# Moving eight ScalarE casts behind the softmax work of a layer, and renaming the semaphore that GpSimd's weight scaling waits on

## The chip, the cores and the metric

The kernel runs on one core of one Trainium2 chip. The metric is the device time of one execution in microseconds (us). The engines are TensorE (PE in the profile; PEld is its weight load), VectorE (DVE), ScalarE (ACT), GpSimd (POOL) and SyncE (SP), which here only issues DMAs.

## The reference, cut to what matters

The reference is a decoder of four layers over x of shape 8 x 128 x 256 (eight sequences, called n below). Each layer adds an attention part, a cross part and a feed-forward part to x. Three parts in a row matter here:

```python
x = x + _L1_ffn_ref(_layernorm(x), ...)        # L1f: eight small experts
x = x + _L2_attn_ref(_layernorm(x), W_qkv, W_o)  # L2a: 16 heads of 16, ALiBi, causal
x = x + _L2_xattn_ref(_layernorm(x), ctx, ...)   # L2x: fp8-rounded inputs, two attentions
```

L2a is, for each of the eight sequences, `softmax(q k^T / 4 + alibi + causal) v`, then the projection `W_o`. L2x first divides its normed input by per-channel scales and rounds it to fp8, and multiplies by `wq`, `wqx`, `wk`, `wv`; the products with q and k are then layer-normed over each head. The kernel folds the scales into those weights and takes from each weight row the mean over its head, so that the mean of the layer norm needs no work later.

## The kernel before, in words

Each engine has its own instruction list in a fixed order, and the engines meet only at semaphores. A semaphore such as `const_done` or `proj_done` is counted up for the whole program and is shared by all layers; a table per layer says at which count the layer begins (`L2a_start`, `L2x_start`, ...), and every wait is written as that start plus a number. Before L2a, eight instructions have counted `const_done` up (two on GpSimd, lines 1081 and 1083, lines 2338 and 2359 on VectorE, and lines 2395 and 2396 on VectorE, twice each); `L2a_start['const']` is 8.

**GpSimd's list around L2a.** After L1x it builds the ALiBi table (line 1176). Then comes the weight preparation of L2x: `wfs` (line 1197), a tiny product of scales that counts `L2x_factors_done` to 1 and is waited for by GpSimd itself; eight scalings of `w_v2`, `w_k2`, `w_q2`, `w_qx2` (`L2x_scale`, line 1180), and eight centrings (`L2x_centre`, lines 1183 to 1191: a tree of adds over each head, then the mean taken off). Its results are first read by TensorE in L2x (`centred_done`). Behind the preparation in the same list stand the works for L2a: `L2a_norm(n)` (line 1235), which writes the normed row block that TensorE transposes (two for the start, then n = i + 2 in pass i), and in each pass i the two subtractions of the row maximum `L2a_sub(i, 0)` and `L2a_sub(i, 1)` (line 1239), followed by `L2x_rest` (line 1223, i even) or `L2x_lo` (line 1228, i odd).

**The three-part weight of L2x.** The projection weight `w_p2` is split into three bf16 parts, in eight pieces q. For each piece ScalarE casts the raw piece (`L2x_hi(q)`, line 1771), GpSimd takes the cast from the raw piece (`L2x_rest(q)`), ScalarE casts that rest (`L2x_mid(q)`, line 1775) and GpSimd writes the last part (`L2x_lo(q)`). In L2a pass i does `hi` and `rest` of piece i/2 when i is even, `mid` and `lo` of it when i is odd.

**L2a itself** runs nine passes i. In pass i the engines do, each in its own order:

- VectorE: `L2a_bias(i, 0)` (L2894), `L2a_max(i, 0)` (L2900), `L2a_bias(i, 1)`, `L2a_keys(i + 1)` (L2888), `L2a_max(i, 1)`, in pass 7 `L2x_u(0)` (L2859), `L2a_scale(i - 1)` (L2904 and L2908), `L2a_resid(i - 1)` (L2912), in pass 7 `L2x_quantise(0)` and `(1)` (L2867 to L2875).
- TensorE: `L2a_scores(i)` (L4050), `L2a_pTr(i - 1, 1)` (L4058), `L2a_qk(i + 1)` (L4035), `L2a_pv(i - 1)` (L4070, L4074), `L2a_value(i + 1)` (L4041), `L2a_pTr(i, 0)` (L4058), `L2a_uTr(i + 2)` (L4028, i below 6), `L2a_project(i - 1)` (L4080).
- ScalarE: `L2a_pTc(i - 1, 1)` (L1809), `L2a_qTc(i + 1)` (L1791), `L2x_hi` or `L2x_mid`, `L2a_exp(i, 0)` (L1803), `L2a_vc(i + 1)` (L1798), `L2a_pTc(i, 0)`, `L2a_exp(i, 1)`, `L2a_unTc(i + 2)` (L1785, i below 6), in pass 7 `L2x_unT(0)` (L1766).

VectorE starts L2a with statistics and six small memsets; the last of them (line 2921) counts `const_done` up by one, and TensorE waits for that count ahead of its first `L2a_pv`. In pass 1 VectorE computes reciprocals and factors for L2x (lines 2946 to 2950) and counts `L2x_factors_done` to 2; in pass 3 it waits for 2 ahead of `L2x_stats(0)`.

Of the kernel before, what the change touches and what calls it, by code (L numbers as in the profile page):

```python
# [9 lines left out]
ALU = mybir.AluOpType  # L10
# [98 lines left out]
def build_program(nc, dram, out_d):  # L109
# [88 lines left out]
    stack = ExitStack()  # L198
    with stack:
# [3 lines left out]
        def view(memory, start, shape, dtype=F32):  # L203

            n = 1
            for d in shape:
                n *= d
            words = n if dtype in (F32, I32) else n // 2
            v = memory[:, start:start + words]
            if dtype is not F32:  # L210
                v = v.bitcast(dtype)
            if len(shape) > 1:
                names = 'abcd'[:len(shape)]
                v = v.rearrange(f"p ({' '.join(names)}) -> p {' '.join(names)}", **dict(zip(names, shape)))
            return v
# [301 lines left out]
        sq = view(sbuf, 48968, [6, 128])  # L517
# [13 lines left out]
        cat = view(sbuf, 45128, [4, 128])  # L531
# [59 lines left out]
        def L2f_dve_items(g):  # L591
# [98 lines left out]
        L2a_start = {'const': 8, 'factor': 6, 'bn': 32, 'stats': 32, 'lnvar': 12, 'rstd': 12, 'u': 16, 'uT': 4, 'unT': 4, 'qTc': 1, 'kTc': 4, 'v': 4,  # L690
                     'vc': 4, 'score': 4, 'prod': 24, 'max': 8, 'sub': 8, 'exp': 8, 'pT': 8, 'pTc': 8, 'o': 4, 'recip': 4, 'norm': 12, 'proj': 12,
                     'resid': 20}
        L2x_start = {'scaled': 2, 'sums': 4, 'centred': 5, 'bn': 40, 'stats': 40, 'ln': 8, 'factor': 7, 'u': 24, 'uT': 12, 'unT': 12, 'ratio': 4,
                     'clip': 2, 'expo': 4, 'magic': 4, 'sum': 8, 'q': 1, 'k': 8, 'v': 12, 'sq': 12, 'ss': 4, 'lnvar': 14, 'rstd': 14, 'norm': 20,
                     'vc': 12, 'qTc': 9, 'kTc': 12, 'score': 12, 'max': 24, 'exp': 24, 'recip': 12, 'prob': 4, 'pT': 24, 'pTc': 24, 'o': 12,
                     'cat': 7, 'proj': 20, 'resid': 28, 'hi': 5, 'mid': 5, 'lo': 5}
        L2f_start = {'stats': 48, 'ln': 16, 'rstd': 78, 'u': 32, 'uT': 20, 'unT': 20, 'up': 12, 'down': 4, 'q': 65, 'score': 76, 'max': 88,
                     'sub': 24, 'exp': 88, 'mask': 1, 'prod': 40, 'silu': 16, 'sum': 40, 'proj': 84, 'resid': 36}
        L3a_start = {'const': 9, 'bn': 48, 'stats': 64, 'u': 40, 'uT': 28, 'unT': 28, 'q': 73, 'v': 76, 'lnvar': 78, 'rstd': 86, 'norm': 84,
                     'vc': 76, 'qTc': 73, 'kTc': 76, 'score': 84, 'max': 96, 'exp': 96, 'recip': 76, 'pT': 88, 'pTc': 88, 'o': 76, 'cat': 71,  # L700
                     'proj': 92, 'resid': 44, 'sub': 32, 'aoT': 4, 'bias': 8}
        L3f_start = {'const': 10, 'bn': 56, 'stats': 72, 'u': 48, 'uT': 36, 'unT': 36, 'q': 81, 'v': 84, 'ss': 68, 'lnvar': 86, 'rstd': 94, 'vc': 84,
                     'qTc': 81, 'kTc': 84, 'score': 116, 'max': 128, 'exp': 128, 'recip': 92, 'prob': 68, 'pT': 120, 'pTc': 120, 'o': 92, 'cat': 79,
                     'proj': 100, 'resid': 52, 'sub': 64, 'ur': 8, 'xr': 16, 'mod': 4, 'low': 4, 't': 4, 'gate': 12, 'up': 20, 'silu': 144,
                     'prod': 136}
# [11 lines left out]
        const_done = stack.enter_context(nc.semaphore('const_done'))  # L717
# [75 lines left out]
        L1f_matmul_done = stack.enter_context(nc.semaphore('L1f_matmul_done'))  # L793
# [38 lines left out]
        L2x_p1_loaded = stack.enter_context(nc.semaphore('L2x_p1_loaded'))  # L832
        rest_done = stack.enter_context(nc.semaphore('rest_done'))
        L2x_c_loaded = stack.enter_context(nc.semaphore('L2x_c_loaded'))
        L2x_factors_done = stack.enter_context(nc.semaphore('L2x_factors_done'))
        L2x_w_loaded = stack.enter_context(nc.semaphore('L2x_w_loaded'))
        oTc_done = stack.enter_context(nc.semaphore('oTc_done'))
        oq_done = stack.enter_context(nc.semaphore('oq_done'))
# [212 lines left out]
        def _(pool):  # L1051
# [142 lines left out]
                return w.rearrange('p (h d) -> p h d', d=128)  # L1194

            pool.wait_ge(L2x_c_loaded, 64)
            pool.tensor_tensor(wfs[:, :, :], insc[:, :, :], wsc[:, 0:4].unsqueeze(2).to_broadcast([128, 4, 2]), ALU.mult).then_inc(L2x_factors_done, 1)
            pool.wait_ge(L2x_factors_done, 1)
            for c in range(2):
                L2x_scale(c, L2x_heads(w_v2[:, c, :]), wfs[:, 3, c:c + 1])  # L1200
            for c in range(2):
# [172 lines left out]
        def _(act):  # L1374
# [408 lines left out]
            def L2a_unTc(n):  # L1783
                act.wait_ge(uT_done, L2a_start['uT'] + n + 1)
                act.activation(L2a_unT[:, :, :], L2a_front[:, 0:256], ACT.Copy).then_inc(unT_done, 1)  # L1785

            def L2a_qTc(n):
                act.wait_ge(k_done, n + 1)
                if n > 0:
                    act.wait_ge(score_done, L2a_start['score'] + n)  # L1790
                act.activation(L2a_qT[:, :, :], L2a_front[:, 0:256], ACT.Copy).then_inc(qTc_done, 1)  # L1791

            def L2a_vc(n):
                act.wait_ge(v_done, L2a_start['v'] + n + 1)
                if n > 1:
                    act.wait_ge(o_done, L2a_start['o'] + n - 1)
                for e in range(2):
                    last = act.activation(L2a_v[n % 2][:, :, 48 * e:48 * e + 16], L2a_front[:, 0:256].rearrange('p (j e d) -> p j e d', e=2, d=16)[:, :, e, :], ACT.Copy)  # L1798
                last.then_inc(vc_done, 1)

            def L2a_exp(n, a):
                act.wait_ge(sub_done, L2a_start['sub'] + 2 * n + a + 1)
                act.activation(L2a_P[a][:, :, :], L2a_P[a][:, :, :], ACT.Exp, scale=0.25).then_inc(exp_done, 1)  # L1803

            def L2a_pTc(n, a):
                act.wait_ge(pT_done, L2a_start['pT'] + 2 * n + a + 1)
# [11 lines left out]
            for i in range(9):  # L1818
                if i > 0:
                    L2a_pTc(i - 1, 1)  # L1820
                if i < 7:
                    L2a_qTc(i + 1)
                if i % 2 == 0:
                    if i == 0:
                        act.wait_ge(L1f_matmul_done, 138)
                    L2x_hi(i // 2)
                else:
                    L2x_mid(i // 2)
                if i < 8:
                    L2a_exp(i, 0)  # L1830
                if i < 7:
                    L2a_vc(i + 1)
                if i < 8:
                    L2a_pTc(i, 0)
                    L2a_exp(i, 1)
                if i < 6:
                    L2a_unTc(i + 2)
                if i == 5:
                    L2x_factor(0)
                if i == 7:  # L1840
                    act.wait_ge(L2x_w_loaded, 96)
                    L2x_unT(0)
# [375 lines left out]
        def _(dve):  # L2218
# [707 lines left out]
            for i in range(9):  # L2926
                if i < 8:
                    L2a_bias(i, 0)
                    L2a_max(i, 0)
                    L2a_bias(i, 1)  # L2930
                if i < 7:
                    L2a_keys(i + 1)
                if i < 8:
                    L2a_max(i, 1)
                if i == 7:
                    L2x_u(0)
                if i > 0:
                    L2a_scale(i - 1)
                    L2a_resid(i - 1)
                if i == 7:  # L2940
                    L2x_quantise(0)
                    L2x_quantise(1)
                if i == 1:
                    dve.wait_ge(L2x_w_loaded, 96)
                    dve.wait_ge(L2x_c_loaded, 64)
                    dve.memset(eps2[:, :], 1e-10)
                    dve.reciprocal(inrc[:, :, :], insc[:, :, :])
                    dve.reciprocal(smr[:, :], smo[:, :])
                    dve.tensor_tensor(wps[:, :], wsc[:, 4:5], wsc[:, 5:6], ALU.mult)
                    dve.tensor_scalar(nws[:, :, :], nw2[:, 2:4, :], 0.08838834764831845, None, ALU.mult).then_inc(L2x_factors_done, 1)  # L2950
                if i == 3:
                    dve.wait_ge(L2x_factors_done, 2)
                    L2x_stats(0)
                if i == 8:
                    L2x_quantise(2)
                    L2x_quantise(3)
# [1851 lines left out]
```

## Time and profile before

| | |
|---|---|
| median of 3 runs | 2198.75 us (2197.39 to 2199.45) |
| the profiled execution | 2198.75 us, of which the recorded span is 2197.0 us |
| PE, DVE, ACT, POOL busy | 86%, 68%, 49%, 49% of the span |
| mean granted TensorE clock | 0.93 of full speed |
| L1f, four passes | about 564 to 745.6 us |
| L2a, nine passes | 746.9 to about 849 us |

The span is the time from the first to the last recorded instruction; 1.75 us of the execution's time lie outside of it. Times of instructions are counted from the start of the span.

### The profile page before, as it was taken

To read this page: it belongs to the slowest core of one execution; us is meant where nothing else is said; L and a number is where in the kernel's file an instruction comes from. 1 tells how busy PE (TensorE), PEld (TensorE's weight loads), DVE (VectorE), ACT (ScalarE), POOL (GpSimd) and SP (SyncE) were. 2 spreads that over 40 slices of the span, in tenths; PEclk is the share of its full clock that TensorE was granted. 3 is DMA by queue.
4 is the path that set the end of the run, shared out by engine and by line. 5 is a ranking of instruction groups with operands and counts; after the bars stand their busy time and mean duration, and the time that the engine had idled before them with its cause. 6 is when DMAs were issued, how large, how long until landed. Compare 5 with 4: busy or idle time off the path is not lost.

```text
span 2197.0 us, 32570 instructions
## 1 busy us (share of the span) xinstructions
PE 1883.8 (86%) x11446; PEld 1386.8 (63%) x11446; DVE 1492.2 (68%) x2547; ACT 1083.9 (49%) x2348; POOL 1083.1 (49%) x791
## 2 busy tenths in 40 slices
PE   7577788798899896899999999678888789877999
PEld 6111157545789774677777777566777655545888
DVE  5688843474764484777777776489999858665543
ACT  4444422253223264666666666366666546534443
POOL 2599931120880173755555554499999800012221
PEclk9788899599899898999999999789999889998999
DMA  4111002120400010100000001000000020000000
GB/s 158 45 34 34 0 1 75 51 102 3 171 0 0 0 30 20 49 23 1 1 1 1 1 1 39 19 1 1 1 1 27 1 78 1 1 0 1 6 9 8
DMA packets 22162, 54.80 MB, mean 25 GB/s; under 512 B 8463, under 2 KB 13752, under 8 KB 19592
## 3 DMA queue, kind: packets, MB, share of 16 engines
q1 hardware_dynamic: 22024, 53.01, 7.2%
q8 instruction: 81, 1.33, 0.2%
q14 instruction: 57, 0.47, 0.1%
HBM read 44.61 MB, written 1.05 MB: 21 GB/s over the span
## 4 chain that ended last, share of the span: by engine, by line
PE 53%; DVE 17%; POOL 11%; issue 11%; ACT 7%; SPq 1%; DMA 0%; DVEq 0%; POOLq 0%; ACTq 0%
POOL sbuf L1308 4%; PE psum L4121 4%; DVE sbuf L2289 3%; PE psum L4182 3%; PE psum L3499 2%; PE psum L4254 2%; POOL sbuf L1316 2%; DVE psum L3084 1%; PE psum L4607 1%; POOL sbuf L1107 1%; PE psum L4628 1%; PE psum L4614 1%; PE psum L4169 1%; PE psum L4153 1%; PE psum L4125 1%
## 5 line engine op out<-in xcount | busy, mean ns | idle before, releaser
L1308 POOL TENSOR_TENSOR sbuf<-sbuf 128x1035 f32<-128x1035 f32 x128 | 248.3, 1969 | 0.9 <-ACT sbuf L1946 0.9
L4254 PE MATMUL psum<-sbuf 128*128 128x128 f32 (+1 forms) x1024 | 146.4, 295 | 58.9 <-ACT sbuf L1955 41.4
L1955 ACT ACTIVATE sbuf<-sbuf 128x1001 f32<-128x1001 f32 (+1 forms) x128 | 141.5, 1137 | 104.6 <-DVE sbuf L3092 70.6
L4254 PEld LDWEIGHTS psum<-sbuf 128*128 128x128 f32 (+1 forms) x1024 | 128.5, 155 | 80.5 <-ACT sbuf L1955 60.1
L1263 POOL TENSOR_TENSOR sbuf<-sbuf 128x512 f32<-128x512 f32 x64 | 66.7, 1042 | 187.7 <-DVE sbuf L2980 187.7
L1107 POOL TENSOR_TENSOR sbuf<-sbuf 128x1024 f32<-128x1024 f32 x64 | 149.8, 2354 | 17.0 <-DVE sbuf L2289 17.0
L2289 DVE TENSOR_TENSOR_SCAN sbuf<-psum,sbuf 128x1024 f32<-128x1024 f32 x64 | 144.7, 2278 | 12.5 <-ACT psum L1429 6.2
L3447 PE MATMUL psum<-sbuf 96*128 96x512 bf16 x256 | 83.7, 439 | 74.3 <-DVE sbuf L2289 33.0
L1879 ACT ACTIVATE sbuf<-psum,sbuf 128x128 f32<-128x128 f32 x256 | 90.6, 366 | 107.3 <-DVE sbuf L2974 107.3
L3084 DVE SCALAR_TENSOR_TENSOR psum<-sbuf,psum 128x1024 f32<-128x1024 f32 (+1 forms) x96 | 122.3, 1274 | 16.5 <-PE psum L4244 9.4
L1429 ACT ACTIVATE psum<-psum,sbuf 128x1016 f32<-128x1016 f32 x64 | 69.0, 1082 | 125.7 <-PE psum L3447 125.7
L4121 PE MATMUL psum<-sbuf 128*128 128x512 f32 x256 | 124.0, 608 | 3.5 <-POOL sbuf L1259 3.5
L3092 DVE TENSOR_TENSOR sbuf<-psum,sbuf 128x1024 f32<-128x1024 f32 (+1 forms) x96 | 116.4, 1212 | 3.3
L3447 PEld LDWEIGHTS psum<-sbuf 96*128 96x128 bf16 x256 | 18.8, 103 | 152.3 <-DVE sbuf L2289 63.8
L4182 PE MATMUL psum<-sbuf 128*128 128x256 bf16 x768 | 95.1, 274 | 18.6 <-POOL sbuf L1271 18.3
L4182 PEld LDWEIGHTS psum<-sbuf 128*128 128x128 bf16 x768 | 71.2, 98 | 44.9 <-POOL sbuf L1271 35.8
L1269 POOL TENSOR_TENSOR sbuf<-sbuf 128x512 f32<-128x512 bf16 x64 | 74.4, 1163 | 49.7 <-DVE sbuf L2993 48.1
L1363 POOL TENSOR_TENSOR sbuf<-sbuf 128x1024 f32<-128x1024 f32 x16 | 30.3, 1914 | 129.6 <-DVE sbuf L3339 129.6
L1271 POOL TENSOR_TENSOR sbuf<-sbuf 128x512 bf16<-128x512 f32 x64 | 81.1, 1268 | 5.0
L2969 DVE TENSOR_TENSOR sbuf<-psum,sbuf 128x512 f32<-128x512 f32 x64 | 44.2, 691 | 57.0 <-ACT sbuf L1863 57.0
L3478 PE MATMUL psum<-sbuf 128*32 128x512 f32 x256 | 78.8, 748 | 4.0 <-POOL sbuf L1107 4.0
L1316 POOL TENSOR_TENSOR sbuf<-sbuf 128x1024 f32<-128x1024 f32 (+1 forms) x32 | 69.0, 2155 | 21.0 <-DVE sbuf L3084 21.0
(895 smaller groups left out, 5143.1 us busy)
## 6 DMA issues: line engine op xcount, KB each, us to landing
sbuf<-sbuf SPq DMA_DIRECT2D x42, 128.0 KB, 2.4
sbuf<-w_p_d SPq DMA_DIRECT2D x8, 512.0 KB, 3.8
sbuf<-w_qkv_d SPq DMA_DIRECT2D x3, 768.0 KB, 4.3
sbuf<-w_e_d SPq DMA_DIRECT2D x1, 2048.0 KB, 7.8
sbuf<-w_gu_d SPq DMA_DIRECT2D x1, 2048.0 KB, 10.0
sbuf<-w_gu_d SPq DMA_DIRECT2D x2, 1024.0 KB, 7.9
sbuf<-w_dn_d SPq DMA_DIRECT2D x1, 2048.0 KB, 17.1
sbuf<-w_q_d SPq DMA_DIRECT2D x1, 2048.0 KB, 8.1
```

The costliest lines, as they stand in the source:

```text
L1107: pool.tensor_tensor(L0a_hc[i % 4][:, :], L0a_hs[i % 2][:, :], L0a_Cr[g % 4][:, :], ALU.mult).then_inc(hc_done, 1)
L1308: pool.tensor_tensor(P_r[g % 7][:, :, :], rows.unsqueeze(2).to_broadcast([128, 23, 45]), cols.unsqueeze(1).to_broadcast([128, 23, 45]), AL ...
L1316: pool.tensor_tensor(Q_r[g % 6][:, 0:w], M_r[L2f_pool_items(g) % 2][:, 0:w], Pf_r[g % 7][:, o:o + w], ALU.mult).then_inc(poolprod_done, 1)
L1879: last = act.activation(prob[:, h, :], L2x_s[:, h, :], ACT.Exp, bias=smax[:, h:h + 1], accum_out=esum[:, h:h + 1])
L1955: act.activation(Q_r[g % 6][:, 0:w], Q_r[g % 6][:, 0:w], ACT.Silu, scale=q8_p[n % 2][:, h:h + 1]).then_inc(silu_done, 1)
L2289: dve.tensor_tensor_scan(L0a_hs[i % 2][:, :], L0a_dAf[i % 2][:, :], L0a_us[i % 3][:, :], 0.0, ALU.mult, ALU.add).then_inc(scan_done, 1)
L3084: dve.scalar_tensor_tensor(M[:, 0:w], Pf_r[g % 7][:, o:o + w], t8_p[n % 2][:, h, 7:8], zps[:, 0:w], ALU.is_ge, ALU.mult).then_inc(mask_don ...
L3092: dve.tensor_tensor(Q_r[g % 6][:, 0:w], Mps[:, 0:w], Pf_r[g % 7][:, o:o + w], ALU.mult).then_inc(prod_done, 1)
L3447: last = pe.matmul(out[:, 512 * h:512 * h + 512], rows, L0a_stack[g % 4][0:96, a, 512 * h:512 * h + 512], start=True, stop=True)
L4121: last = pe.matmul(L2x_q[:, :, :], xs[:, vq, c, :], wq[:, c, 512 * g:512 * g + 512], start=c == 0, stop=c == 1)
L4182: last = pe.matmul(L2x_out[:, :], cat16[:, h, :], w_p3[p][:, 4 * (i % 8) + h, :], start=i % 8 == 0 and h == 0 and p == 0, stop=i % 8 == 7 ...
L4254: last = pe.matmul(Gps[0:m, c, :], Q_r[g % 6][:, 128 * c:128 * c + m], ident[:, :], start=h == 0 and c % 4 == 0, stop=h == 7, skip_group_c ...
```

## The change

Two edits. First, the product `wfs` on GpSimd counts `const_done` instead of a semaphore of its own, and GpSimd waits for `const_done` to reach `L2x_start['const'] + 1`; `L2x_start` gets `'const': 9`, and the starts of the later layers move up by one. VectorE's factors keep a semaphore of their own under a new name, and VectorE's wait in pass 3 is for its own instruction alone. Second, in ScalarE's pass the cast `L2x_hi` or `L2x_mid` stands after `L2a_unTc(i + 2)` instead of ahead of `L2a_exp(i, 0)`.

```diff
-        L2x_start = {'scaled': 2, 'sums': 4, ...}
+        L2x_start = {'const': 9, 'scaled': 2, 'sums': 4, ...}
-        L3a_start = {'const': 9, ...}
+        L3a_start = {'const': 10, ...}
-        L3f_start = {'const': 10, ...}
+        L3f_start = {'const': 11, ...}
...
-        L2x_factors_done = stack.enter_context(nc.semaphore('L2x_factors_done'))
+        L2x_inverse_done = stack.enter_context(nc.semaphore('L2x_inverse_done'))
...
             pool.wait_ge(L2x_c_loaded, 64)
-            pool.tensor_tensor(wfs[:, :, :], insc[:, :, :], wsc[:, 0:4].unsqueeze(2).to_broadcast([128, 4, 2]), ALU.mult).then_inc(L2x_factors_done, 1)
-            pool.wait_ge(L2x_factors_done, 1)
+            pool.tensor_tensor(wfs[:, :, :], insc[:, :, :], wsc[:, 0:4].unsqueeze(2).to_broadcast([128, 4, 2]), ALU.mult).then_inc(const_done, 1)
+            pool.wait_ge(const_done, L2x_start['const'] + 1)
...
                 if i < 7:
                     L2a_qTc(i + 1)
-                if i % 2 == 0:
-                    if i == 0:
-                        act.wait_ge(L1f_matmul_done, 138)
-                    L2x_hi(i // 2)
-                else:
-                    L2x_mid(i // 2)
                 if i < 8:
                     L2a_exp(i, 0)
...
                 if i < 6:
                     L2a_unTc(i + 2)
+                if i % 2 == 0:
+                    if i == 0:
+                        act.wait_ge(L1f_matmul_done, 138)
+                    L2x_hi(i // 2)
+                else:
+                    L2x_mid(i // 2)
...
-                    dve.tensor_scalar(nws[:, :, :], nw2[:, 2:4, :], 0.08838834764831845, None, ALU.mult).then_inc(L2x_factors_done, 1)
+                    dve.tensor_scalar(nws[:, :, :], nw2[:, 2:4, :], 0.08838834764831845, None, ALU.mult).then_inc(L2x_inverse_done, 1)
                 if i == 3:
-                    dve.wait_ge(L2x_factors_done, 2)
+                    dve.wait_ge(L2x_inverse_done, 1)
                     L2x_stats(0)
```

## Rows read from the trace of the kernel before

**Rows 1.** Timeline of POOL: start us, us, engine, line, operation [idle before, releaser].

```profile
568.33 7.45 POOL L1180 TENSOR_TENSOR sbuf<-sbuf 128x1024 f32<-128x1024 f32 x4
...
597.66 3.63 POOL L1187 TENSOR_TENSOR sbuf<-sbuf 128x512 f32<-128x512 f32 x6
...
607.73 4.15 POOL L1187 TENSOR_TENSOR sbuf<-sbuf 128x512 f32<-128x512 f32 x6
...
653.63 1.90 POOL L1191 TENSOR_TENSOR sbuf<-sbuf 128x1024 f32<-128x1024 f32 x1
748.49 1.24 POOL L1235 TENSOR_SCALAR sbuf<-sbuf 128x256 f32<-128x256 f32 x1 [92.96 <-ACT sbuf L1781]
```

**Rows 2.** Timeline of DVE at the start of L2a.

```profile
748.23 0.27 DVE L2921 MEMSET sbuf<- 128x256 f32 x1
```

**Rows 3.** By stretch: us; PE, PEld, DVE, ACT, POOL busy; PEclk, DMA.

```profile
563.97:610.58 46.61, 46.60 (x334) 44.47 (x335) 27.74 (x69) 11.76 (x29) 44.17 (x46) 0.95 0.34 137
610.58:658.13 47.55, 44.53 (x334) 41.85 (x334) 30.45 (x63) 11.76 (x29) 42.06 (x43) 1.00 0.00 0
658.13:701.87 43.74, 43.74 (x335) 41.80 (x334) 19.69 (x63) 11.75 (x29) 0.00 (x0) 1.00 0.00 0
...
745.60:749.70 4.10, 0.00 (x0) 0.00 (x0) 3.90 (x18) 0.50 (x2) 1.21 (x1) 1.00 0.01 2
...
752.00:756.00 4.00, 2.79 (x14) 2.50 (x12) 0.68 (x1) 0.38 (x1) 0.00 (x0) 0.50 0.00 0
```

**Rows 4.** One line's instructions: min/median/max ns, first and last start.

```profile
L2746 DVE TENSOR_SCALAR sbuf<-sbuf x4: 222/1080/3642, 572.0 to 706.7; 128x7 f32<-128x7 f32 x4
```

**Rows 5.** The chain that ended last, in L2a: start us, us, what.

```profile
777.68 1.13 PE psum L4080 x4
...
826.62 1.13 PE psum L4080 x4
```

**Rows 6.** Timeline of L2a, passes 0 and 2.

```profile
770.20 0.38 ACT L1785 ACTIVATE sbuf<-psum 128x256 f32<-128x256 f32 x1
...
782.52 1.90 POOL L1239 TENSOR_TENSOR sbuf<-sbuf 128x1024 f32<-128x1024 f32 x1 [1.72 <-DVE sbuf L2900]
...
783.02 1.05 ACT L1771 ACTIVATE sbuf<-sbuf 128x1024 bf16<-128x1024 f32 x1
...
784.45 1.06 ACT L1803 ACTIVATE sbuf<-sbuf 128x1024 f32<-128x1024 f32 x1 [0.38 <-POOL sbuf L1239]
...
785.56 1.09 PE L4058 MATMUL psum<-sbuf 128*128 128x128 f32 x8
...
786.49 0.38 PE L4028 MATMUL psum<-sbuf 128*128 128x128 f32 x2
786.69 1.02 ACT L1809 ACTIVATE sbuf<-psum 128x1024 f32<-128x1024 f32 x1 [0.56 <-PE psum L4058]
...
787.22 2.13 POOL L1223 TENSOR_TENSOR sbuf<-sbuf 128x1024 f32<-128x1024 f32 x1
...
787.61 1.05 ACT L1803 ACTIVATE sbuf<-sbuf 128x1024 f32<-128x1024 f32 x1
788.56 0.38 ACT L1785 ACTIVATE sbuf<-psum 128x256 f32<-128x256 f32 x1
...
789.34 1.22 POOL L1235 TENSOR_SCALAR sbuf<-sbuf 128x256 f32<-128x256 f32 x1
```

**Rows 7.** Timeline of L2a, end of pass 7.

```profile
836.54 1.05 ACT L1803 ACTIVATE sbuf<-sbuf 128x1024 f32<-128x1024 f32 x1
...
837.70 0.81 ACT L1766 ACTIVATE sbuf<-psum,sbuf 128x128 f32<-128x128 f32 x2
```

**Rows 8.** Timelines of POOL and DVE in L2x, and all of L2867.

```profile
892.83 1.26 POOL L1271 TENSOR_TENSOR sbuf<-sbuf 128x512 bf16<-128x512 f32 x1
...
893.67 0.69 DVE L2867 TENSOR_TENSOR sbuf<-sbuf 128x256 f32<-128x256 f32 x1
...
L2867 DVE TENSOR_TENSOR sbuf<-sbuf x32: 411/414/694, 838.5 to 1294.6; 128x256 f32<-128x256 f32 x32
```

More of the change, by code:

```diff
@@ L692, in build_program @@
                      'resid': 20}
[L693 to L696, printed above, removed]
+        L2x_start = {'const': 9, 'scaled': 2, 'sums': 4, 'centred': 5, 'bn': 40, 'stats': 40, 'ln': 8, 'factor': 7, 'u': 24, 'uT': 12, 'unT': 12,
+                     'ratio': 4, 'clip': 2, 'expo': 4, 'magic': 4, 'sum': 8, 'q': 1, 'k': 8, 'v': 12, 'sq': 12, 'ss': 4, 'lnvar': 14, 'rstd': 14,
+                     'norm': 20, 'vc': 12, 'qTc': 9, 'kTc': 12, 'score': 12, 'max': 24, 'exp': 24, 'recip': 12, 'prob': 4, 'pT': 24, 'pTc': 24,
+                     'o': 12, 'cat': 7, 'proj': 20, 'resid': 28, 'hi': 5, 'mid': 5, 'lo': 5}
         L2f_start = {'stats': 48, 'ln': 16, 'rstd': 78, 'u': 32, 'uT': 20, 'unT': 20, 'up': 12, 'down': 4, 'q': 65, 'score': 76, 'max': 88,
                      'sub': 24, 'exp': 88, 'mask': 1, 'prod': 40, 'silu': 16, 'sum': 40, 'proj': 84, 'resid': 36}
-        L3a_start = {'const': 9, 'bn': 48, 'stats': 64, 'u': 40, 'uT': 28, 'unT': 28, 'q': 73, 'v': 76, 'lnvar': 78, 'rstd': 86, 'norm': 84,
+        L3a_start = {'const': 10, 'bn': 48, 'stats': 64, 'u': 40, 'uT': 28, 'unT': 28, 'q': 73, 'v': 76, 'lnvar': 78, 'rstd': 86, 'norm': 84,
                      'vc': 76, 'qTc': 73, 'kTc': 76, 'score': 84, 'max': 96, 'exp': 96, 'recip': 76, 'pT': 88, 'pTc': 88, 'o': 76, 'cat': 71,
                      'proj': 92, 'resid': 44, 'sub': 32, 'aoT': 4, 'bias': 8}
-        L3f_start = {'const': 10, 'bn': 56, 'stats': 72, 'u': 48, 'uT': 36, 'unT': 36, 'q': 81, 'v': 84, 'ss': 68, 'lnvar': 86, 'rstd': 94, 'vc': 84,
+        L3f_start = {'const': 11, 'bn': 56, 'stats': 72, 'u': 48, 'uT': 36, 'unT': 36, 'q': 81, 'v': 84, 'ss': 68, 'lnvar': 86, 'rstd': 94, 'vc': 84,
                      'qTc': 81, 'kTc': 84, 'score': 116, 'max': 128, 'exp': 128, 'recip': 92, 'prob': 68, 'pT': 120, 'pTc': 120, 'o': 92, 'cat': 79,
```

## The prediction

> **What bounds the kernel now.** I read the page first, for its span of 2197.0 us; the execution's own time is 2198.75 us, 1.75 us more, and equals the median of the three runs, so the sum below stands against 2198.75. No engine is saturated over the whole program, so the averages decide nothing. The timelines of the four engines around the edited lines do: the reader should look for which instruction stands behind which in one engine's list, and at what moment the counts are reached.
>
> GpSimd prepares the L2x weights from 568.33 to 655.53 us without a pause, while TensorE is in L1f, and then stands idle for 92.96 us until L2a's first norm at 748.49 [rows 1]. The preparation is therefore hidden now. L1f itself is bound by TensorE: the third pass has 43.74 us of PE work in 43.74 us [rows 3]. L2a's passes last 9.79 us each: `L2a_project` of pass 1 starts at 777.68 and that of pass 6 at 826.62, five passes later [rows 5]. They follow a loop of VectorE (bias, max, bias, keys, max, reciprocal, product) and TensorE (project, scores), in which neither ScalarE's nor GpSimd's order matters as long as they are in time.
>
> **Edit 1: the wait of the weight preparation.** The count decides. Before L2a `const_done` has been counted to 8. On GpSimd `wfs` makes it 9, at 568.3 us. The new wait asks for 9 + 1 = 10. Only one instruction can bring the tenth count: VectorE's memset at line 2921, the start of L2a, which ends at 748.23 + 0.27 = 748.50 [rows 2]. So GpSimd is held from 568 to 748.5 us, with the whole preparation behind the wait, and behind the preparation `L2a_norm(0)`, on which the first transpose of L2a depends. VectorE, TensorE and ScalarE have nothing else to do: their next L2a works all come from that norm. It can't deadlock, as nothing ahead of the memset needs the preparation (L1f runs two passes without GpSimd after it has ended).
>
> The preparation takes 653.63 + 1.90 - 568.33 = 87.20 us in its present place. One of its groups of six adds took 4.15 us there where an equal one took 3.63 [rows 1]; VectorE was busy in L1f then, and will be nearly idle now, so I take 0.5 off: 86.7. It begins at about 748.55 and ends at 835.3, and the norm follows where it now follows at 748.49. Cost 86.7 us; bounds 86.5 and 87.3. Nothing covers it: L2a has no work for other engines ahead of its first norm, except statistics that are hidden now too.
>
> What comes back is in L1f. While GpSimd works there, single VectorE instructions stretch: L2746 takes 222 ns in one pass and 3642 ns in another [rows 4]. VectorE is busy 27.74 and 30.45 us in the first two passes against 19.69 in the third, 18.8 us more in all, but TensorE hides most of it: the second pass takes 47.55 against 43.74 us, 3.8 more; the first takes 46.61, 2.9 more, of which about 2.3 are its slow clock (a mean of 0.95 over 46.61 us is 4.7 us at half speed, which loses 2.3) [rows 3]. I take 3.8 + 0.3 = 4.1 us back; bounds 0 (if the pauses had another cause) and 4.6.
>
> After the hold TensorE starts L2a cold, but it does so now: it is idle from 745.60 to 749.70, and at 752 to 756 us its clock is 0.50, which is the lower level, 1.2 GHz [rows 3]. So the first pass repeats as it is, and I take 0 for the clock, with 0 to 4 as bounds (two passes of project and scores at half clock would cost 2 x 2 x about 1 us).
>
> VectorE's wait in pass 3 becomes a wait for its own instruction of pass 1. It costs nothing before either, since `wfs` was done at 568 us. The renamed starts of L3a and L3f ask for the same events as before. Edit 1 is worth +86.7 - 4.1 = +82.6 us.
>
> **Edit 2: the casts go behind `L2a_unTc`.** ScalarE does the same nine casts. Ahead of `L2a_exp` they cost nothing now, for VectorE and TensorE set the pass. What the move makes late is GpSimd: `L2x_rest` and `L2x_lo` wait for the cast, and behind them stand `L2a_norm(i + 3)` and `L2a_sub(i + 1, 0)`. I use the present times, with the hold left out.
>
> Pass 0: `L2a_unTc(2)` starts at 770.20 [rows 6]; successive ScalarE records overlap by about 0.1, so `hi(0)` starts at 770.48 and ends at 771.53. `rest(0)` starts at 771.58, the norm 2.12 later (787.22 to 789.34) at 773.70, the subtraction 1.24 later at 774.94. From a subtraction at 782.52 to the end of `L2a_uTr` at 786.49 + 0.38, behind which `L2a_project` stands on TensorE, there are 4.35 us [rows 6]. So `project(0)` can start at 779.29, not 777.68 [rows 5]: +1.61.
>
> From then on a loop closes through ScalarE, GpSimd and TensorE: cast to rest or lo 1.05 + 0.05, to norm 2.12, to subtraction 1.24, to exp 1.93 (782.52 to 784.45), to pTr 1.11 (785.56), to pTc 1.13 (786.69), to the second exp 0.92 (787.61), to unTc 0.95 (788.56), to the next cast 0.28 [rows 6]. That is 10.78 us against the 9.79 of VectorE and TensorE, 0.99 more per pass. It holds for `project(1)` to `project(4)`: +1.61 + 4 x 0.99 = +5.57. After pass 5 there is no norm and no unTc in the loop, it falls under 9.79, and the delay stays as it is.
>
> At the end of pass 7 (again on the old times) `mid(3)` now comes between `L2a_exp(7, 1)` at 836.54 and `L2x_unT(0)` at 837.70 [rows 7]. The cast takes ScalarE from 837.49, so unT starts at 838.44, 0.74 later, and VectorE's first L2867 at 839.28 instead of 838.54 (838.51, where unT ends, and a semaphore). But `lo(3)`, which waits for the cast, now runs on GpSimd from 838.59 to 840.72. A L2867 that met a GpSimd instruction running from 892.83 to 894.09 took 0.69 us from 893.67 [rows 8], so it ended 0.27 after that one; free of one it takes 0.41, its least [rows 8]. I take the same here: it ends at 840.72 + 0.27 = 840.99, not at 838.54 + 0.41 = 838.95, +2.0 in all. Behind it the quantisation, `L2a_scale(7)` and the first products of L2x follow without slack. If it isn't held, the step costs 0.74; if it is held only by the 0.28 that the row shows as its stretch, 1.0.
>
> The Trainium skill, "SBUF — State Buffer", section "Who interferes with whom", says that a VectorE instruction with both inputs in SBUF waits out a GpSimd instruction that reads SBUF, for its whole length. By that rule this step costs the same 2.0; by the stretch in the row alone the forecast would be 1.0 lower. The row agrees with the rule as far as it goes, with its 0.28.
>
> Edit 2: +5.6 + 2.0 = +7.6 us; bounds 0 and 10.
>
> **Sum.** 2198.75 + 86.7 - 4.1 + 7.6 = 2288.95, say 2289.0 us (span 2287.2).
>
> **Rivals.**
>
> A. Edit 2 is hidden. The loop through GpSimd has slack in the rows that I count as path, or VectorE's loop absorbs it. For it: GpSimd is idle 1.72 us ahead of the subtraction at 782.52 [rows 6]. Against it: `rest` ends some 4 us later than now, more than 1.72. Time 2198.75 + 82.6 = 2281.4.
>
> B. L1f gives nothing back, because the long VectorE instructions of its first passes have a cause of their own. For it: nothing but that causes are inferred. Against it: VectorE's busy time falls to 19.69 exactly with GpSimd's going to 0.00 [rows 3]. Time 2289.0 + 4.1 = 2293.1.
>
> C. The change doesn't hold GpSimd: the count is already 10 when `wfs` is done, from an increment that I don't see. Then the preparation stays under L1f. With edit 2 as worked out the time is 2198.75 + 7.6 = 2206.4, slower by 0.35%.
>
> D. The other side: as in C no hold, and the loop of edit 2 stays below 9.79 us, because the casts fall into ScalarE's idle time (0.56 us ahead of 786.69 alone [rows 6]). The mechanism is the early count; it decides from the moment that ten counts are there at 568 us. Then nothing of both edits is left: 2198.75 us, not slower.
>
> **How the numbers follow.** The forecast with both costs in force has 0.80, A 0.10, B 0.05, C 0.03, D 0.02. The likeliest gives 2289.0. From below, the range reaches to A less half a microsecond for L1f's larger gain: 2280.5; from above, to 87.3 for the preparation, nothing back in L1f and some slow clock: 2198.75 + 87.3 + 7.6 + 3 = 2296.7, say 2297. That leaves C and D out and little else. A change of 0.2% (4.4 us) is about what a measurement of this kernel can tell. Faster has 0.01 (D with a gain, which no row supports), the same 0.02, slower 0.97.
>
> **What the profile after would show.** GpSimd idle from 568 to 748 less L1f's gain, so to about 744.4; the first L1180 right behind the memset of L2921; the last L1191 87 us later and L1235 behind it. TensorE without a matmul for about 91 us between L4012 and L4028. L2746, L2764 and L2791 short in all four L1f passes, each pass 43.7 us apart from the cold start of the first. In L2a the distance between two L4080 10.8 us up to pass 5 and 9.8 after, L1223 or L1228 starting after L1785, and the chain running over ACT L1771 or L1775, POOL L1223 or L1228, L1235 and L1239 there. At the end one L2867 of about 1.7 us. Wrong would be: L1180 still at 568 us (C, D); L4080 every 9.8 us (A); passes of 47 us in L1f (B); a preparation much unlike 87 us; or a later stage that shifts, since I take everything behind L2a as unchanged.

## The result, and the profile after

The changed kernel takes 2286.97 us in the median of 4 runs (2281.55 to 2290.01), the kernel before on the same chip 2199.1 (2197.39 to 2199.81). The ratio is 1.0398 with a 95% interval of 1.0376 to 1.0421: 82.7 to 92.6 us slower, 87.5 in the middle. The forecast was 2289.0 us, with 2280.5 to 2297.0 as its range.

The page of the profiled execution begins with its span, 89.0 us more than before; its own time is 2287.72 us.

```profile
span 2286.0 us, 32570 instructions
```

The timeline of POOL (start, duration, line, [idle before, releaser]) answers to [rows 1].

```profile
573.61 0.20 POOL L1197 TENSOR_TENSOR sbuf<-sbuf 128x8 f32<-128x8 f32 x1
749.14 7.44 POOL L1180 TENSOR_TENSOR sbuf<-sbuf 128x1024 f32<-128x1024 f32 x4 [175.33 <-DVE sbuf L2921]
...
778.36 3.58 POOL L1187 TENSOR_TENSOR sbuf<-sbuf 128x512 f32<-128x512 f32 x6
...
788.36 3.58 POOL L1187 TENSOR_TENSOR sbuf<-sbuf 128x512 f32<-128x512 f32 x6
...
833.49 1.89 POOL L1191 TENSOR_TENSOR sbuf<-sbuf 128x1024 f32<-128x1024 f32 x1
835.37 1.24 POOL L1235 TENSOR_SCALAR sbuf<-sbuf 128x256 f32<-128x256 f32 x1
```

GpSimd computes `wfs` at 573.6 us and then waits 175.33 us for one memset of VectorE, L2921. The preparation, which lay under L1f before, now runs from 749.14 to 835.38, 86.24 us, and L2a's first norm L1235 is right behind it. Before, the norm was preceded by 92.96 us of idle time [rows 1]; that idle time was the cover, and it is gone.

The table by stretch shows L1f's first two passes, the hold, and the start of L2a. Its columns are those of [rows 3].

```profile
569.50:615.80 46.30, 46.28 (x342) 44.35 (x342) 22.83 (x71) 11.73 (x29) 4.18 (x9) 0.97 0.35 137
615.80:659.50 43.70, 43.70 (x334) 41.76 (x333) 19.65 (x63) 11.73 (x29) 0.00 (x0) 1.00 0.00 0
...
746.90:835.37 88.47, 0.00 (x0) 0.00 (x0) 4.39 (x23) 0.50 (x2) 81.10 (x80) 0.52 0.00 0
...
836.00:840.00 4.00, 2.77 (x12) 2.40 (x13) 0.00 (x0) 0.78 (x3) 1.83 (x2) 0.50 0.00 0
...
842.90:846.00 3.10, 2.43 (x22) 1.60 (x22) 0.00 (x0) 0.83 (x3) 0.71 (x1) 1.00 0.03 5
```

In 88.47 us TensorE executes nothing, VectorE 4.39 and ScalarE 0.50 us. The second pass of L1f is down to 43.70 us from 47.55 [rows 3]. The single VectorE lines show why (min/median/max ns); L2746 reached 3642 before [rows 4].

```profile
L2746 DVE TENSOR_SCALAR sbuf<-sbuf x4: 221/224/224, 576.2 to 707.2; 128x7 f32<-128x7 f32 x4
...
L2791 DVE TENSOR_SCALAR sbuf<-sbuf x4: 404/406/406, 587.1 to 718.2; 128x256 f32 x4
```

In L2a the projections of passes 1 to 5 start 10.75 us apart where [rows 5] gave 9.79 (timeline of PE):

```profile
864.23 1.03 PE L4080 MATMUL psum<-sbuf 128*128 128x256 f32 x4
...
874.98 1.03 PE L4080 MATMUL psum<-sbuf 128*128 128x256 f32 x4
...
907.22 1.03 PE L4080 MATMUL psum<-sbuf 128*128 128x256 f32 x4
```

The chain that ended last (start, us, what) runs through the loop that edit 2 closes, where before it ran over VectorE and TensorE alone:

```profile
899.72 2.14 POOL sbuf L1223
901.86 1.20 POOL sbuf L1235
903.07 1.87 POOL sbuf L1239
...
904.96 1.07 ACT sbuf L1803
...
906.07 1.10 PE psum L4058 x8
...
907.20 1.02 ACT sbuf L1809
908.23 0.94 ACT sbuf L1803
909.17 0.28 ACT sbuf L1785
909.44 0.95 ACT sbuf L1775
...
910.47 2.14 POOL sbuf L1228
```

From `rest` at 899.72 to `lo` at 910.47 there are 10.75 us. L1785, the unTc, has 0.28 us of it. Last, the end of pass 7, which answers to [rows 7] and [rows 8]:

```profile
927.85 1.05 ACT L1775 ACTIVATE sbuf<-sbuf 128x1024 bf16<-128x1024 f32 x1
...
928.80 0.80 ACT L1766 ACTIVATE sbuf<-psum,sbuf 128x128 f32<-128x128 f32 x2
928.98 2.12 POOL L1228 TENSOR_TENSOR sbuf<-sbuf 128x1024 bf16<-128x1024 f32 x1 [2.86 <-ACT sbuf L1775]
...
929.63 1.75 DVE L2867 TENSOR_TENSOR sbuf<-sbuf 128x256 f32<-128x256 f32 x1 [1.49 <-ACT sbuf L1766]
```

`lo(3)` ends at 931.10 and L2867, which was ready at 929.63, at 931.38: it waited for the whole rest of the GpSimd instruction and then needed 0.28 us.

By stage the profiled executions compare as follows, in us, from the start of one instruction to the start of another and good to about 0.1. L1f is from the first L3838 to the last L2845, the hold from there to the first L1235, L2a from there to the first L4121, L2x from there to the first L4254, and L2f to the last L4254.

| kernel | first L1168 | L1f | hold | L2a | L2x | L2f |
|---|---|---|---|---|---|---|
| before | 552.1 | 182.4 | 2.1 | 101.2 | 566.4 | 347.2 |
| before, second trace | 557.5 | 181.9 | 2.1 | 100.6 | 563.5 | 346.8 |
| changed | 557.7 | 177.4 | 88.5 | 106.7 | 566.3 | 344.9 |
| changed, second trace | 557.9 | 177.5 | 88.4 | 106.7 | 566.3 | 344.8 |
| edit 1 alone | 557.5 | 177.4 | 88.6 | 100.6 | 563.8 | 346.3 |
| edit 2 alone | 555.9 | 182.5 | 2.1 | 108.5 | 564.0 | 344.9 |
| half of the preparation held | 560.5 | 178.7 | 41.6 | 101.3 | 566.2 | 347.2 |
| edit 2, norm ahead | 559.3 | 182.5 | 2.1 | 104.0 | 563.2 | 345.6 |
| casts ahead of the second exp | 551.7 | 182.5 | 2.1 | 103.7 | 564.2 | 344.9 |
| one wait written twice | 552.6 | 182.5 | 2.1 | 100.6 | 563.3 | 346.7 |
| pieces of 8 heads | 560.6 | 181.7 | 2.1 | 100.4 | 566.1 | 344.7 |
| pieces of 4 heads | 552.8 | 178.9 | 2.1 | 100.0 | 566.0 | 344.7 |

For the changed kernel against the first trace of before: -5.0 in L1f, +86.4 for the hold, +5.5 in L2a, 86.9 in the three stages that the edits touch. The rest of the 89.0 is +5.6 ahead of them and -3.5 behind them, in stages in which nothing changed. The 5.6 go with a lower clock: from 290 us to the first L1168 its mean was 0.88 in the first trace of before and 0.86 in the changed kernel's.

### The profile page after: what moved, and what is told of

Same layout as the page of the kernel before. It is cut to its first block, busy times and chain, and to the rows that moved or that the text cites. A ratio compares the mean times of both kernels' runs of the same rounds, so it can differ in the third digit from the quotient of the medians.

```text
span 2286.0 us, 32570 instructions
## 1 busy us (share of the span) xinstructions
PE 1876.6 (82%) x11446; PEld 1382.9 (60%) x11446; DVE 1477.4 (65%) x2547; ACT 1081.9 (47%) x2348; POOL 1082.1 (47%) x791
## 3 DMA queue, kind: packets, MB, share of 16 engines
HBM read 44.61 MB, written 1.05 MB: 20 GB/s over the span
## 4 chain that ended last, share of the span: by engine, by line
PE 49%; POOL 18%; DVE 14%; issue 11%; ACT 6%; SPq 1%; DMA 0%; DVEq 0%; POOLq 0%; ACTq 0%
POOL sbuf L1308 6%; PE psum L4121 4%; DVE sbuf L2289 3%; PE psum L4182 3%; POOL sbuf L1316 2%; PE psum L3499 2%; DVE psum L3084 1%; PE psum L4607 1%; PE psum L4628 1%; PE psum L4614 1%; PE psum L4153 1%; PE psum L4169 1%; PE psum L4125 1%; PE psum L4133 1%; PE psum L4357 1%
## 5 line engine op out<-in xcount | busy, mean ns | idle before, releaser
L4254 PE MATMUL psum<-sbuf 128*128 128x128 f32 (+1 forms) x1024 | 143.9, 291 | 61.1 <-ACT sbuf L1955 43.9
L4254 PEld LDWEIGHTS psum<-sbuf 128*128 128x128 f32 (+1 forms) x1024 | 126.3, 153 | 82.1 <-ACT sbuf L1955 61.8
L3447 PE MATMUL psum<-sbuf 96*128 96x512 bf16 x256 | 83.3, 436 | 75.8 <-DVE sbuf L2289 32.3
L4121 PE MATMUL psum<-sbuf 128*128 128x512 f32 x256 | 124.0, 608 | 3.5 <-POOL sbuf L1259 3.5
L1180 POOL TENSOR_TENSOR sbuf<-sbuf 128x1024 f32<-128x1024 f32 (+1 forms) x8 | 21.8, 2745 | 175.3 <-DVE sbuf L2921 175.3
L1269 POOL TENSOR_TENSOR sbuf<-sbuf 128x512 f32<-128x512 bf16 x64 | 74.5, 1164 | 49.7 <-DVE sbuf L2993 48.1
```

The source lines that it names most:

```text
L3447: last = pe.matmul(out[:, 512 * h:512 * h + 512], rows, L0a_stack[g % 4][0:96, a, 512 * h:512 * h + 512], start=True, stop=True)
L4121: last = pe.matmul(L2x_q[:, :, :], xs[:, vq, c, :], wq[:, c, 512 * g:512 * g + 512], start=c == 0, stop=c == 1)
L4254: last = pe.matmul(Gps[0:m, c, :], Q_r[g % 6][:, 128 * c:128 * c + m], ident[:, :], start=h == 0 and c % 4 == 0, stop=h == 7, skip_group_c ...
```

## The experiments

Each kernel is built from one of the two by the edit shown. Line numbers in their rows may be one to six higher than in the kernel before.

**Edit 2 alone** (the second half of the diff, on the kernel before).

```diff
+                if i < 6:
+                    L2a_unTc(i + 2)
+                if i % 2 == 0:
+                    if i == 0:
+                        act.wait_ge(L1f_matmul_done, 138)
+                    L2x_hi(i // 2)
+                else:
+                    L2x_mid(i // 2)
```

> The second edit alone: the casts behind L2a_unTc, every semaphore as before. Theory (the loop cast, rest or lo, norm, subtraction, exp, pTr, pTc, exp, unTc closes in 10.78 us against 9.79): two L4080 in a row start 10.7 to 10.8 us apart up to pass 5 and 9.8 after, the last unT of L2x's first block waits for mid(3), L2867 there takes about 1.7 us, and the kernel is 5.5 to 7.6 us slower (0.25 to 0.35%). Rival A (hidden behind VectorE and TensorE): L4080 every 9.79 us and 0 us. A second rival, that the changed kernel's 10.75 us passes came from the cold start after the long hold and not from the order: then the passes here, with no hold, last 9.8.

Measured: 2203.6 us against 2198.01, ratio 1.0022 (1.0008 to 1.0036), 1.8 to 7.9 us slower. The projections start at 781.74, 792.49 and 803.25, 10.75 apart, without any hold, so the second rival falls, and so does A. L2a takes 108.5 us against 101.2 and 100.6, +7.3 to +7.9. One pass is longer yet. From the timeline of PE, the starts of two passes:

```profile
803.25 1.03 PE L4080 MATMUL psum<-sbuf 128*128 128x256 f32 x4
814.63 1.92 PE L4080 MATMUL psum<-sbuf 128*128 128x256 f32 x4
```

The table by stretch (start:end, length, then sums of PE, PEld, DVE, ACT and POOL, then mean granted clock), inside that pass:

```profile
811.00:816.00 5.00, 3.25 (x15) 2.79 (x14) 1.85 (x2) 2.94 (x5) 2.58 (x2) 0.73 0.10 40
```

The granted clock has a mean of 0.73 there, so part of the stretch was at the lower level of 1.2 GHz, after TensorE had waited 1.75 us ahead of L4058; the pass took 11.38 us. That clock fall is 0.6 us of this trace's L2a.

**Edit 1 alone** (the first half of the diff; the casts at their old place).

```diff
-            pool.wait_ge(L2x_factors_done, 1)
+            pool.wait_ge(const_done, L2x_start['const'] + 1)
```

> The first edit alone: the GpSimd wait for the count 10, the casts where they were. Theory: L1180 starts right behind the memset of L2921, the preparation takes 86.2 us as in the changed kernel, four L1f passes of 43.7 us (the first with its cold start), L2a passes of 9.79 us: 86.3 less 4.1 to 5, so 81 to 82.5 us slower (3.7%). Rival B (L1f gives nothing back): 86.3 us or more, and a pass of 47 us in L1f. Rival C (no hold): 0 us.

Measured: 2280.79 us, ratio 1.0371 (1.0345 to 1.0397), 75.8 to 87.3 us slower, 81.5 in the middle. L1f 177.4, L2a 100.6 with passes of 9.79. In the hold (table by stretch) TensorE does nothing:

```profile
746.80:835.40 88.60, 0.00 (x0) 0.00 (x0) 4.39 (x23) 0.50 (x2) 81.28 (x81) 0.52 0.00 0
```

Of the three stages, L1f gives 5.0 or 4.5 back, by the trace of before that it is held against, the hold costs 86.5, and L2a is 0.6 shorter than in the first trace of before and as long as in the second: +80.9 to +81.9. Rivals B and C fall.

**The changed kernel again.**

> The changed kernel once more, both edits, beside each of them alone on one chip. If the two are independent, its extra time is the sum of the two others within 1.5 us. If they share something (the casts matter only after a cold start, or the hold hides the casts) it is less by the 5 to 7 us of the casts. Its runs spread by 8.5 us where those of the kernel before spread by 2.4; if that is the clock falling at other moments in stages that no edit touches, the trace shows other clock rows than the first one between 290 and 560 us.

Measured: 2288.65 us (2284.86 to 2296.11), ratio 1.0418 (1.0388 to 1.0448). The sum of the two ratios above their 1 is 0.0393, which lies in its interval and not within 1.5 us of its middle: 0.0418 - 0.0393 is 5.5 us. The stages say it more finely. L2a with both edits takes 106.7, with edit 1 alone 100.6: the casts cost 6.1 us after a hold and 7.3 to 7.9 without. They are not hidden by it; 0.6 of the difference is the clock fall of edit 2's own trace. The rest stands mostly behind the last projection: from its start to the first L4121 there are 4.96 us with both edits against 5.36 with edit 1 alone, and 5.56 with edit 2 alone against 4.96 or 5.36 in the two traces of before. Why that piece varies is not shown. The second trace of the changed kernel had its first L1168 at 557.9 us and a clock of 0.51 between 290 and 300 us, almost the 557.7 and 0.52 of the first, so it does not show what its runs spread by.

**The wait in the middle of the preparation.**

```diff
+            pool.wait_ge(const_done, L2a_start['const'] + 1)
             for c in range(2):
                 L2x_scale(6 + c, L2x_heads(w_qx2[:, c, :]), wfs[:, 1, c:c + 1])
```

> The kernel before with the wait for VectorE's memset put in the middle of the preparation, ahead of the scaling of w_qx2, so that only what stands behind it there (39.65 us in the trace of before, 39.4 in the quieter place) is held; the first half runs in L1f as before. Theory (the cost is the length of the work behind the wait, less what L1f gets back): 39.4 less 3 to 4 of the second L1f pass, 35 to 37 us slower (1.6%). Rival (the cost is that of the wait or of the cold start, whatever stands behind it): 80 us or more. If L1f gives nothing back: 39.4.

Measured: 2242.54 us, ratio 1.0187 (1.0155 to 1.0219), 34.1 to 48.1 us slower. Timeline of POOL:

```profile
620.71 3.61 POOL L1191 TENSOR_TENSOR sbuf<-sbuf 128x2048 f32<-128x2048 f32 x1
753.15 7.16 POOL L1180 TENSOR_TENSOR sbuf<-sbuf 128x2048 f32<-128x2048 f32 x2 [128.84 <-DVE sbuf L2922]
...
792.57 1.24 POOL L1236 TENSOR_SCALAR sbuf<-sbuf 128x256 f32<-128x256 f32 x1
```

The hold is 41.6 us, 39.5 more than without; L1f is 3.7 shorter, as its second pass is at 43.7 us; L2a is as before. The three stages give 35.9, within the 35 to 37 that was expected. The median shows 44.5 (2242.54 less 2198.01); the profiled execution has its first L1168 at 560.5, 8.4 us later than in the first trace of before, in a part that is the same program, and that is the difference in the trace; that it is also the one in the median is likely, not shown. The rival of a fixed cost falls: the price is the length of the work behind the wait.

**Edit 2 with GpSimd's norm ahead of rest and lo.**

```diff
+            L2a_norm(2)
             for i in range(8):
-                if i < 6:
-                    L2a_norm(i + 2)
                 L2a_sub(i, 0)
                 L2a_sub(i, 1)
+                if i < 5:
+                    L2a_norm(i + 3)
```

> The second edit alone (casts behind L2a_unTc), with GpSimd's order changed as well: L2a_norm(i + 3) stands ahead of L2x_rest or L2x_lo instead of behind it. Theory (a loop through GpSimd of 10.78 us sets the pass): without the norm's 1.24 the loop is 9.54, under VectorE's and TensorE's 9.79, so two L4080 start 9.8 us apart again; what is left is some 0.4 us in pass 1 and the 2.0 at the end of pass 7. From the first L1235 to the first L4121 about 103.5 us, where the kernel before has 101.2 and the second edit alone 108.5. Rival (the late casts themselves cost, about one cast per pass, whoever stands behind them): 10.75 us passes and 108 us again.

Measured: 2200.27 us against 2198.97, ratio 1.0005 (0.9991 to 1.0019). L2a takes 104.0 us. The projections:

```profile
794.83 1.13 PE L4081 MATMUL psum<-sbuf 128*128 128x256 f32 x4
804.61 1.13 PE L4081 MATMUL psum<-sbuf 128*128 128x256 f32 x4 [0.22 <-DVE sbuf L2909]
```

They start 9.78 apart, although ScalarE's order is exactly that of edit 2. So a late cast alone doesn't cost 0.96 us per pass. `rest`, `lo` and the subtraction still come behind it here; what has left the loop is the norm with its 1.24 us, and without it the loop is shorter than 9.79. The last two projections are still 10.53 us apart, the price of `mid(3)` and `lo(3)` at the end of pass 7.

**The casts ahead of the second exp.**

```diff
                     L2a_pTc(i, 0)
+                if i % 2 == 0:
...
+                    L2x_hi(i // 2)
+                else:
+                    L2x_mid(i // 2)
                 if i < 8:
                     L2a_exp(i, 1)
```

> The casts at a third place, between L2a_pTc(i, 0) and L2a_exp(i, 1), everything else as before. Theory: the loop becomes cast 1.10, rest or lo 2.12, norm 1.24, subtraction 1.93, exp 1.11, pTr 1.13, pTc 0.92, together 9.55 us, under 9.79; passes of 9.8 us, some 0.4 us in pass 1 and about 1.1 at the end, 102.7 us from the first L1235 to the first L4121. Rival (every place behind the first exp costs the cast's 0.95 us per pass, since it delays the second exp): passes of 10.7 us and 108 us or more.

Measured: 2200.94 us, ratio 1.0019 (1.0004 to 1.0033); L2a 103.7 us, 1.0 more than expected. Behind the first distance the projections start 9.79 us apart, then 9.64 as in every kernel here, and the last two 9.59 where 8.49 is usual, which is the 1.1 that was expected at the end:

```profile
776.71 1.13 PE L4081 MATMUL psum<-sbuf 128*128 128x256 f32 x4 [0.41 <-DVE sbuf L2909]
...
787.80 1.13 PE L4081 MATMUL psum<-sbuf 128*128 128x256 f32 x4 [0.60 <-DVE sbuf L2909]
...
797.59 1.13 PE L4081 MATMUL psum<-sbuf 128*128 128x256 f32 x4 [0.60 <-DVE sbuf L2909]
```

The first distance, 11.09 us, accounts for the excess. Its cause is in the timeline between the two projections:

```profile
778.16 2.13 POOL L1228 TENSOR_TENSOR sbuf<-sbuf 128x1024 bf16<-128x1024 f32 x1 [1.65 <-ACT sbuf L1775]
...
778.56 1.75 DVE L2950 TENSOR_TENSOR sbuf<-sbuf 128x1 f32<-128x1 f32 x1
```

L2950 is VectorE's product of two scales for L2x (line 2949 of the kernel before), on a single element per partition. It took 0.09 or 0.10 us in each of the eleven other traces; here it met `lo(0)` near its start and ended with it, at 780.3, 1.65 us late. VectorE's next bias and maximum, which the pass waits for, stand behind it. The rival of 0.95 us per pass falls.

**The kernel before again, and with one wait written twice.**

```diff
             pool.wait_ge(L2x_factors_done, 1)
+            pool.wait_ge(L2x_factors_done, 1)
```

> The kernel before once more, for a second trace of it: what its untouched stages vary by. The first L1168 came at 552.1 us in its first trace and at 555.9 to 560.5 in the five traces of changed kernels, though nothing ahead of it differs. If that is chance of the execution, it may come anywhere from 552 to 561 here; if it is fixed for one program, at 552.1 again. The part from the first L3838 to the last L2845 should be 182.4 us again, and from the first L1235 to the first L4121 101.2.

> A null test: the kernel before with GpSimd's wait for wfs written twice, which is met at once the second time. Theory: same time within 0.2%, 182.4 us for L1f and 101.2 for L2a; the first L1168 may lie elsewhere than at 552.1. If one more wait moves the whole time by more than 3 us, differences of that size between the other kernels say nothing about their edits, and only the stages can be compared.

Measured: one run of 2198.82 us, and 2200.15 us with a ratio of 1.0003 (0.9990 to 1.0016). The same program had its first L1168 at 552.1 in one execution and at 557.5 in another, so its place is not fixed by the program and varies from execution to execution. It goes with the clock in a stretch that no edit touches. The next two rows are from the table by stretch of the kernel before, from its first and its second trace:

```profile
290.00:300.00 10.00, 7.58 (x34) 5.08 (x35) 4.48 (x7) 2.32 (x10) 3.56 (x3) 1.00 0.01 3
```

```profile
290.00:300.00 10.00, 9.20 (x23) 5.06 (x24) 1.98 (x3) 0.99 (x5) 0.97 (x1) 0.53 0.01 2
```

The clock at the start of L2a differs too. From the timelines of PE, first and second trace again:

```profile
756.07 2.08 PE L4041 MATMUL psum<-sbuf 128*128 128x256 f32 x4 [1.27 <-DVE sbuf L2888]
```

```profile
761.02 1.13 PE L4041 MATMUL psum<-sbuf 128*128 128x256 f32 x4 [1.27 <-DVE sbuf L2888]
```

In all twelve traces of the table a clock of 0.94 to 1.00 between 290 and 300 us goes with a first L1168 at 551.7 to 555.9, and one of 0.50 to 0.53 with 557.5 to 560.6.

**A version meant to beat the kernel before: shorter GpSimd instructions in L1f.** Of the kernel before, with h = 8 and h = 4 (the scalings and the first adds are divided in the same way):

```diff
-                pool.tensor_tensor(w, w, wmean[:, 0:heads].unsqueeze(2).to_broadcast([128, heads, 128]), ALU.add).then_inc(centred_done, 1)
+                for p in range(0, heads, h):
+                    last = pool.tensor_tensor(w[:, p:p + h, :], w[:, p:p + h, :], wmean[:, p:p + h].unsqueeze(2).to_broadcast([128, h, 128]), ALU.add)
+                last.then_inc(centred_done, 1)
```

> A version meant to beat the kernel before: its order and semaphores as before, but each GpSimd instruction of the weight preparation on more than 8 heads (2048 elements, 3.6 us) is written as two on 8 heads (1.9 us). Theory (a VectorE instruction that meets a GpSimd one waits for its end, and L1f loses time when one such wait is longer than VectorE's slack): the longest L2746, L2764, L2791 in L1f fall from 3.8 to about 2 us, and L1f goes from 182.4 (181.9 in the second trace) to about 179.5 us, 3 us less; the whole time 0.1% less, hardly told from the same. Rival (what L1f loses follows GpSimd's busy time and not the length of its instructions): 182.4 or more, as the pieces add some 1.5 us of GpSimd work.

> The same with pieces of 4 heads (512 elements, about 1.05 us) for every scaling, first add and last add of the preparation. Theory: the waits in L1f are all about 1 us or less and disappear in VectorE's slack, L1f about 178.5 us, though the preparation grows by 5 to 9 us and reaches into the third pass. Rival: 182.4 or more, the preparation being longer and VectorE's waits more numerous.

Measured: ratio 0.9993 (0.9979 to 1.0006) with 8 heads and 0.9989 (0.9976 to 1.0003) with 4; medians 2198.72 and 2196.08 us against 2199.8. L1f takes 181.7 and 178.9 us. The same VectorE line as L2746 above, first with 8, then with 4 heads:

```profile
L2752 DVE TENSOR_SCALAR sbuf<-sbuf x4: 223/1079/1939, 580.5 to 714.5; 128x7 f32<-128x7 f32 x4
```

```profile
L2752 DVE TENSOR_SCALAR sbuf<-sbuf x4: 217/224/1082, 572.0 to 703.9; 128x7 f32<-128x7 f32 x4
```

The longest time of the line falls with the length of the GpSimd instructions: 3642, 1939, 1082 ns. With 4 heads L1f gets 3.0 to 3.5 us back, as expected. With 8 heads it gets 0.2 to 0.7 where 3 us were expected, so that expectation missed. The table by stretch of that trace shows its first two passes:

```profile
572.46:617.75 45.29, 45.29 (x332) 43.27 (x333) 27.61 (x69) 11.74 (x29) 43.09 (x48) 0.97 0.36 141
617.75:665.78 48.03, 45.47 (x334) 43.08 (x332) 28.57 (x63) 11.74 (x29) 44.54 (x53) 0.96 0.00 0
```

The first pass is as short as with the preparation out of L1f (45.27 in the changed kernel, 46.45 before). In the second TensorE is still idle for 2.56 us, where it was for 3.02 before (47.55 less 44.53 [rows 3]), so waits of 1.9 us still cost there. Its mean clock is 0.96, where it was 1.00 in the second pass of every other trace. By an estimate from that row, a mean of 0.96 over 48.03 us is 3.8 us at half speed, which loses 1.9; without that, L1f would have taken about 179.8 us, close to the 179.5 expected. What 8 heads give where the clock doesn't fall stays open, as there is one trace. Neither version can be told from the kernel before in its whole time; the gain of the second is shown for its stage only.

## Why the prediction was right, and where it was off

The forecast named the mechanism of both edits and its time was 2.0 us above the median. That closeness is in part luck, as the last step shows. Its steps:

- **The hold.** Right in place, cause and size. The count asked for was 10, only L2921 could bring it, and [rows 2] gave the moment. Predicted +86.7, measured +86.4; the preparation took 86.24 us instead of 86.7, since each group of six adds became a little shorter (3.58 against 3.63) and not only the one of 4.15. Shown by edit 1 alone and by the half hold: 86.5 and 39.5 us for 86.4 and 39.4 us of work behind the wait.
- **L1f gives back.** Right, mis-sized by 0.4 to 0.9: predicted 4.1, measured 5.0 against the first trace of before and 4.5 against the second. The term that was off is the first pass, 0.3 predicted and 1.2 measured (46.45 against 45.27 from its first L3838 to the next pass's). I had put 2.3 of its excess of 2.9 down to the slow clock, and the second trace of before speaks against that: its first pass took 46.50 us with a mean clock of 0.97, the first trace's 46.45 with 0.95.
- **The clock after the hold.** Predicted as unchanged. L2a with edit 1 alone takes 100.6 us, 0.6 less than in the first trace of before and as much as in the second, so no effect of the hold is shown. What was off is the premise that the first pass repeats as it is: it does not even in one program. The first L4041, 7.6 us after the norm, took 2.08 us in the first trace of before and 1.13 both in its second and in the changed kernel. The range for this term should have had a gain in it as well.
- **Edit 2, the loop.** Right: 10.75 us per pass, 10.78 predicted, and the chain shows its members in the order given. The step into it was 0.7 us (28.86 from the norm to `project(0)` against 28.16 with edit 1 alone), not 1.61, since the walk used the slower first pass of before: `L2a_unTc(2)`, where it begins, started 21.71 us after the first norm there and 19.97 in the changed kernel. Against edit 1 alone L2a is 6.1 us longer, against before 5.5; by itself edit 2 costs 7.3 to 7.9, of which 0.6 are a clock fall of its trace. Predicted 7.6, so as it acted in the changed kernel the term was 1.5 to 2.1 us too high.
- **Edit 2, the end of pass 7.** Predicted 2.0, and the last two projections are 10.59 us apart against 8.49 with edit 1 alone, 2.1. The value rested on one row with a stretch of 0.28 [rows 8]; the changed kernel shows a stretch of 1.34 us for the same line, 1.75 against 0.41. The rule of the Trainium skill, "SBUF — State Buffer", section "Who interferes with whom", under which the whole length is waited for, agrees with this; the lower price of 1.0 did not come true.
- **Everything else unchanged.** Right on average and wrong for one trace. The stages ahead of the edits were 5.6 us later and those behind 3.5 us shorter than in the trace that the prediction was made from, in places that no edit touches; for the first of the two the clock is shown above. The sum of the predicted terms, 90.2 us, stands against 86.9 in the three stages, so the terms were 3.3 us high; the whole differs by 1.2 from the profiled execution's 2287.72 us because the rest of the trace happened to be 2.1 us longer. That part of the agreement is luck.

Of the rivals, A is excluded by the passes of 10.75 us, B by L1f, C and D by L1180 at 749 us. VectorE's new wait, a step costed at nothing, shows nothing. What neither the plan nor the forecast says: TensorE ahead of its first `L2a_pv` and VectorE behind its memsets still wait for a count of 9, which was VectorE's memset L2921 before. In the changed kernel `wfs` brings the 9 at 573.8 us, so these waits no longer guard the memset. The result stayed correct, as the memset ends at about 749.1 and the first L4070 starts at 858.6, but the guard is gone. A version of both edits in which `wfs` takes the ninth count as its own and VectorE's memset the tenth wasn't tried, since `const_done` would then be counted by two engines with no order between them; edit 2 alone stands for it.

## What to carry to other kernels

A semaphore that is shared by stages makes every wait on it a wait for all counts below, so before a count is put into it, write down which engine brings each number and when: here one number, 10 in place of an own semaphore, tied 86 us of hidden work to the end of the stage that hid it. When an instruction is moved behind others on one engine, follow the loop that it belongs to through every queue and add it up: an order costs nothing until some loop is longer than the one that sets the pace, and then it costs the difference in every pass. What stands behind a late instruction in the loop counts as much as the instruction: with the norm taken out from behind it, the same late cast left the passes at 9.78 us. And a new count put ahead of others shifts what all the old waits mean: two waits for 9 lost the instruction that they were written for.

## What the runs showed that was not expected

- The kernel's time wanders with TensorE's clock: one program had its first L1168 5.4 us apart in two executions, with a granted clock of 1.00 or 0.53 between 290 and 300 us. The 29 runs of before in one comparison lay between 2190.42 and 2205.17 us. Effects of a few microseconds are read from stages, not from the whole.
- How soon TensorE is back at full clock at the start of L2a doesn't follow the length of its idle time. The first L4041 took 2.08 us in one trace of before and 1.13 in the other, each after 4.19 us without a matmul; 2.07 after 43.70 us with half of the preparation held; and 1.13 after 90.51 us in the changed kernel, where the stretch from 842.90 on has a clock of 1.00. There it fell once more a pass later, to a mean of 0.57 from 852 to 856 us.
- A VectorE instruction on 7 elements took 3642 ns where 222 are needed: it started at 615.87 us, and GpSimd's L1180 ran from 615.88 to 619.48. The longest time falls to 1939 and 1082 ns as GpSimd's instructions are cut to a half and a quarter. The cost of this in L1f was 4.5 to 5.0 us; cutting to about 1.05 us gave most of it back, and cutting to 1.9 us is not decided. One such wait can also lengthen a pass of L2a: 1.75 us for a product on one element made a pass of 11.09 us with the casts ahead of the second exp.
